# Ternary weights quantised in an earlier projection, last feed-forward joined with its normalisation, rounding split over two engines

### What is the reference?

```python
def _L3_ffn_ref(x, w_gate, w_up, w_down):
    EPS = 1e-05
    def _quant_weight(w):
        scale = jnp.mean(jnp.abs(w)) + EPS
        wq = jnp.clip(jnp.round(w / scale), -1.0, 1.0)
        return (wq, scale)
    def _quant_act(x):
        s = jnp.max(jnp.abs(x), axis=-1, keepdims=True) / 127.0 + EPS
        xq = jnp.clip(jnp.round(x / s), -128.0, 127.0)
        return (xq, s)
    def _qlinear(x, w):
        wq, ws = _quant_weight(w)
        xq, xs = _quant_act(x)
        y = jnp.einsum('bsi,oi->bso', xq, wq)
        return y * xs * ws
    gate = jax.nn.silu(_qlinear(x, w_gate))
    up = _qlinear(x, w_up)
    return _qlinear(gate * up, w_down)
...
x = x + _L3_xattn_ref(_layernorm(x, axis=-1), ctx_512, ...)
x = x + _L3_ffn_ref(_layernorm(x, axis=-1), L3_ffn_w_gate, L3_ffn_w_up, L3_ffn_w_down)
```

### What was edited?

The raw ternary weights are loaded during layer 2's causal attention, into space that is freed after layer 2's projection. `project` gets them as an argument in layer 2: its VectorE takes the sums and quantises the three weights among its additions, its TensorE takes the total, and its SyncE stores the quantised weights (bfloat16) to DRAM; layer 3's projection loads them back in place of the raw ones. `ffn_ternary_weights` goes. In layer 3 `layernorm` is no block of its own: `ffn_ternary` does the normalisation, and while VectorE is at it, TensorE and ScalarE turn the weights (six groups of eight transposes, one copy each). An activation is quantised as: VectorE takes the maximum, scale and reciprocal; ScalarE multiplies and adds `MAGIC`; VectorE takes `MAGIC` off and writes bfloat16. The clip of the activations to -128 and 127 is gone. The first gate and up projection is issued once three activation tiles are turned, Silu runs one tile further ahead, and `h` has two buffers.

```diff
-def project(K, ahead=None):
+def project(K, ahead=None, ternary=None):
...
             @block.sync
             def _(sp):
                 if ahead is not None:
                     ahead(sp)
+                if ternary is not None:
+                    for k in range(3):
+                        sp.wait_ge(ready.sem, ready.at(k + 1))
+                        sp.dma_start(K.ternary_rows[k], q[:, k, :]).then_inc(stored.sem, 16)
+                    sp.wait_ge(stored.sem, stored.at(48))
...
+                    if ternary is not None and t == 1:
+                        pe.wait_ge(rowed.sem, rowed.at(2))
+                        nc.tensor.matmul(tot[:, 0:3], ones[:, :], sums[:, :], start=True, stop=True).then_inc(total.sem, 1)
...
+                if ternary is not None:
+                    sum_rows()
                 for t in range(NT):
                     dve.wait_ge(made.sem, made.at(t + 1))
                     nc.vector.tensor_tensor(K.x[:, t, :], K.x[:, t, :], bank[:, t % 4, 0:D], ALU.add).then_inc(added.sem, 1)
+                    if ternary is not None and 1 <= t <= 3:
+                        if t == 1:
+                            scales()
+                        quantise(t - 1)
...
-                def quantise(src, tmp, out, top, scale, rscale):
+
+                def span(src, top, scale, rscale):
                     link(nc.vector.tensor_reduce(top, src, AX.X, ALU.max, apply_absolute_value=True))
                     link(nc.vector.tensor_scalar(scale, top, 1.0 / 127.0, EPS, ALU.mult, ALU.add))
-                    link(nc.vector.reciprocal(rscale, scale))
-                    link(nc.vector.tensor_scalar(tmp, src, rscale, MAGIC, ALU.mult, ALU.add))
-                    link(nc.vector.tensor_scalar(tmp, tmp, -MAGIC, 127.0, ALU.add, ALU.min))
-                    link(nc.vector.tensor_scalar(out, tmp, -128.0, None, ALU.max))
+                    nc.vector.reciprocal(rscale, scale).then_inc(ranged.sem, 1)
+
+                def whole(n, src, out):
+                    dve.wait_ge(rounded.sem, rounded.at(n + 1))
+                    return nc.vector.tensor_scalar(out, src, -MAGIC, None, ALU.add)
...
+                norm.vector(dve)
...
+                x_span(0)
                 for t in range(NT):
...
+                    if t + 1 < NT:
+                        x_span(t + 1)
+                    whole(t, xf[:, t, :], xq[:, t, :]).then_inc(xready.sem, 1)
+                    if t + 1 == EARLY:
+                        scales(0, EARLY)
+                scales(EARLY, NT)
+                front(0)
+                for t in range(NT):
+                    if t + 1 < NT:
+                        front(t + 1)
                     if t >= 2:
                         dve.wait_ge(hturned.sem, hturned.at(t - 1))
-                    quantise(h[:, :], h[:, :], hq[:, t % 2, :], hm[:, t:t + 1], hs[:, t:t + 1], hr[:, t:t + 1])
+                    whole(NT + t, h[:, t % 2, :], hq[:, t % 2, :]).then_inc(hready.sem, 1)
                     link(nc.vector.tensor_scalar(ds[:, t:t + 1], hs[:, t:t + 1], ws[:, 2:3], None, ALU.mult))
...
-                gate_up(0)
                 for t in range(NT):
-                    if t + 1 < NT:
-                        gate_up(t + 1)
+                    turn_x(t)
+                    if t == 2:
+                        gate_up(0)
+                pe.wait_ge(xkept.sem, xkept.at(NT))
+                gate_up(1)
+                for t in range(NT):
+                    if t + 2 < NT:
+                        gate_up(t + 2)
                     turn_down(t)
...
+                def round_off(n, src, out, rscale):
+                    act.wait_ge(ranged.sem, ranged.at(n + 1))
+                    nc.scalar.activation(out, src, ACT.Identity, bias=magic[:, :], scale=rscale).then_inc(rounded.sem, 1)
...
+                keep_weights(0)
+                keep_weights(1)
+                norm.scalar(act)
+                for f in range(2, 6):
+                    keep_weights(f)
+                act.wait_ge(scaled.sem, scaled.at(1))
+                for t in range(NT):
+                    round_off(t, K.xn[:, t, :], xf[:, t, :], xr[:, t:t + 1])
+                    if t:
+                        keep_x(t - 1)
+                keep_x(NT - 1)
                 silu(0)
+                silu(1)
                 for t in range(NT):
-                    if t + 1 < NT:
-                        silu(t + 1)
+                    round_h(t)
+                    if t + 2 < NT:
+                        silu(t + 2)
                     act.wait_ge(hturned.sem, hturned.at(t + 1))
                     if t >= 2:
                         act.wait_ge(downed.sem, downed.at(t - 1))
                     nc.scalar.copy(hT[:, t % 2, :, :].rearrange("p i n -> p (i n)"), tp[:, t % 2, :]).then_inc(hkept.sem, 1)
```

More of the change, by code:

```diff
@@ L1110, in attend @@
         vld[u].base += B // 2 * 16
-def project(K, ahead=None):
+def project(K, ahead=None, ternary=None):
     nc = K.nc
     made, added = K.count("pr_made"), K.count("pr_added")
+    loaded, chain, rowed, total, ready, stored = (K.count(f"tw_{n}") for n in ("loaded", "chain", "rowed", "total", "ready", "stored"))
+    links = [0]
     with ExitStack() as ctx:
@@ L1119, in project @@
         bank = ps("bank", [128, 4, 512])
+        if ternary is not None:
+            w, ws = ternary, K.ternary_scale
+            q = sb("q", [128, 3, 2048], BF16)
+            sums, rws, ones = sb("sums", [128, 3]), sb("rws", [128, 3]), sb("ones", [128, 128])
+            tot = ps("tot", [128, 512])
         with nc.Block() as block:
@@ L1134, in _, with link, sum_rows, scales @@
                     last.then_inc(made.sem, 1)
+                    if ternary is not None and t == 1:
+                        pe.wait_ge(rowed.sem, rowed.at(2))
+                        nc.tensor.matmul(tot[:, 0:3], ones[:, :], sums[:, :], start=True, stop=True).then_inc(total.sem, 1)
             @block.vector
             def _(dve):
+                def link(made):
+                    links[0] += 1
+                    made.then_inc(chain.sem, 1)
+                    dve.wait_ge(chain.sem, chain.at(links[0]))
+                def sum_rows():
+                    nc.vector.memset(ones[:, :], 1.0).then_inc(rowed.sem, 1)
+                    dve.wait_ge(loaded.sem, loaded.at(48))
+                    for k in range(3):
+                        last = nc.vector.tensor_reduce(sums[:, k:k + 1], w[:, k, :], AX.X, ALU.add, apply_absolute_value=True)
+                    last.then_inc(rowed.sem, 1)
+                def scales():
+                    dve.wait_ge(total.sem, total.at(1))
+                    link(nc.vector.tensor_scalar(ws[:, :], tot[:, 0:3], 1.0 / (128 * 2048), EPS, ALU.mult, ALU.add))
+                    link(nc.vector.reciprocal(rws[:, :], ws[:, :]))
+                def quantise(k):
+                    link(nc.vector.tensor_scalar(w[:, k, :], w[:, k, :], rws[:, k:k + 1], MAGIC, ALU.mult, ALU.add))
+                    link(nc.vector.tensor_scalar(w[:, k, :], w[:, k, :], -MAGIC, 1.0, ALU.add, ALU.min))
+                    nc.vector.tensor_scalar(q[:, k, :], w[:, k, :], -1.0, None, ALU.max).then_inc(ready.sem, 1)
+                if ternary is not None:
+                    sum_rows()
                 for t in range(NT):
@@ L1140, in _, with attend_causal @@
                     nc.vector.tensor_tensor(K.x[:, t, :], K.x[:, t, :], bank[:, t % 4, 0:D], ALU.add).then_inc(added.sem, 1)
+                    if ternary is not None and 1 <= t <= 3:
+                        if t == 1:
+                            scales()
+                        quantise(t - 1)
     made.base += NT
     added.base += NT
-def attend_causal(K, ins, qT):
+    if ternary is not None:
+        loaded.base += 48
+        chain.base += links[0]
+        rowed.base += 2
+        total.base += 1
+        ready.base += 3
+        stored.base += 48
+def attend_causal(K, ins, qT, ahead):
     nc = K.nc
@@ L1181, in _ @@
                     sp.dma_start(lat[at:at + S, :, at:at + DC], ins["lat"].rearrange("b s d -> s b d")).then_inc(latld.sem, 16)
+                ahead(sp)
             @block.gpsimd
@@ L2018, in load_ternary_weights, with load_ternary_back, ffn_ternary @@
                      ins[name].rearrange("(a p) d -> p a d", p=128)).then_inc(loaded.sem, 16)
-def ffn_ternary_weights(K, ins, gT, uT, dT, ws):
+def load_ternary_back(K, sp):
+    for k in range(3):
+        sp.dma_start(K.ternary_q[:, k, :], K.ternary_rows[k]).then_inc(K.count("tw_back").sem, 16)
+def ffn_ternary(K, q, gT, uT, dT, ws):
     nc = K.nc
-    loaded, chain, rowed, total, ready, turned, kept = (K.count(f"tw_{n}") for n in (
-        "loaded", "chain", "rowed", "total", "ready", "turned", "kept"))
+    I = 1024
+    chain, xready, xturned, xkept, gated, upped, silued, hready, hturned, hkept, downed, added, scaled, read = (
+        K.count(f"ff_{n}") for n in ("chain", "xready", "xturned", "xkept", "gated", "upped", "silued", "hready", "hturned",
```

(127 more changed lines are left out.)

### What did one profiled run look like?

One profiled execution on the slowest core, in us unless ns is written; L12 is line 12 of the kernel. 1 busy time (PEld: TensorE's weight loads), 2 busy tenths in 40 slices (PEclk: granted clock), 3 DMA queues, 4 the chain that ended last, 5 costly groups with the idle time before them and its releaser, 6 DMA issues. The chain is left out here.

```text
span 2678.1 us, 42367 instructions
## 1 busy us (share of the span) xinstructions
PE 2400.1 (90%) x14848; PEld 1661.5 (62%) x14848; DVE 1650.9 (62%) x2615; ACT 952.5 (36%) x1297; POOL 1473.0 (55%) x857
## 2 busy tenths in 40 slices
PE   5979999998899897999999889868878799999955
PEld 5645555557799895555555777766544555555542
DVE  6866777763233234677775349983667577777547
ACT  2214444442333232444444122222311244444412
POOL 2747888881355451888888124531200088888900
PEclk9989999998899898999999879986789899999977
DMA  7554444323442324343542443310000435344110
GB/s 246 195 148 99 96 108 114 87 70 115 118 118 74 113 92 92 81 108 93 119 96 55 162 106 100 98 16 17 0 1 0 92 81 119 94 109 114 37 47 14
DMA packets 112202, 244.09 MB, mean 91 GB/s; under 512 B 45654, under 2 KB 69190, under 8 KB 111264
## 3 DMA queue, kind: packets, MB, share of 16 engines
q1 hardware_dynamic: 112096, 242.67, 34.7%
HBM read 222.99 MB, written 19.64 MB: 91 GB/s over the span
## 5 line engine op out<-in xcount | busy, mean ns | idle before, releaser
L1043 DVE TENSOR_REDUCE at_mx<-at_pm 112x1 f32<-112x500 f32 x1152 | 722.1, 668 | 295.1 <-PE at_pm L855 294.7
L830 POOL TENSOR_TENSOR at_pp<-at_p 125x896 f32<-125x896 f32 x288 | 631.6, 2194 | 179.0 <-ACT at_p L1019 178.8
L1019 ACT ACTIVATE at_p<-at_sc 125x896 f32<-125x896 f32 x576 | 497.8, 915 | 604.0 <-PE at_sc L889 603.8
L900 PE MATMUL at_cx<-at_p,keys_v 125*64 125x448 f32 x2304 | 495.7, 551 | 0.0
L837 POOL TENSOR_TENSOR at_pp<-at_pp 125x896 f32<-125x896 f32 x192 | 405.8, 2114 | 11.5
L855 PE MATMUL at_pm<-keys_kr,at_qr 64*112 64x500 f32 x1152 | 292.4, 454 | 27.3 <-DVE at_mx L1043 18.7
L855 PEld LDWEIGHTS at_pm<-keys_kr,at_qr 64*112 64x112 f32 x1152 | 141.5, 174 | 225.2 <-DVE at_mx L1043 164.1
L900 PEld LDWEIGHTS at_cx<-at_p,keys_v 125*64 125x64 f32 x2304 | 140.2, 136 | 208.9 <-issue 170.4
L880 PE MATMUL at_sc<-at_qh,keys_kh 64*125 64x448 f32 x1152 | 220.5, 369 | 0.0
L889 PE MATMUL at_sc<-at_shift,at_pick 64*125 64x448 f32 x1152 | 218.5, 366 | 0.0
L882 PE MATMUL at_sc<-at_ql,keys_kh 64*125 64x448 f32 x1152 | 217.6, 365 | 0.0
(11 more groups left out here) (368 smaller groups left out, 4298.0 us busy)
## 6 DMA issues: line engine op xcount, KB each, us to landing
keys_kr<-keys_turned_high SPq DMA_DIRECT2D x96, 375.0 KB, 8.7
keys_kh<-keys_turned_high SPq DMA_DIRECT2D x96, 375.0 KB, 5.1
keys_kl<-keys_turned_low SPq DMA_DIRECT2D x96, 375.0 KB, 7.2
keys_v<-keys_roped SPq DMA_DIRECT2D x48, 375.0 KB
ex0s_cx<-choice SPq DMA_DIRECT2D x16, 448.0 KB, 4.8
keys_turned_high<-fq_th SPq DMA_DIRECT2D x8, 750.0 KB, 3.4
keys_turned_low<-fq_tl SPq DMA_DIRECT2D x8, 750.0 KB, 5.0
ex0l_cx<-choice SPq DMA_DIRECT2D x16, 336.0 KB, 4.8
```

Of the source, the lines that this page charges most:

```text
L830: nc.gpsimd.tensor_tensor(pp[:, slot, :, :], p[:, 2 * i % SLOTS, :, :], p[:, (2 * i + 1) % SLOTS, :, :], ALU.add).then_inc(paired.sem, 1)
L900: last = nc.tensor.matmul(cx[64 * z:64 * z + 64, 0, 0:W], v[:, u, c, :], p[:, c % SLOTS, z, :], start=c == 0, stop=c == KC - 1)
L1019: nc.scalar.activation(p[:, c % SLOTS, :, :], sc[0:KP, c % 2, :, 0:W], ACT.Exp).then_inc(exped.sem, 1)
L1043: nc.vector.tensor_reduce(mx3[:, u, at:at + 1], pm[0:PW, m % 2, 0:MW], AX.X, ALU.max).then_inc(maxread.sem, 1)
```

### How fast was the old version?

| what | value |
|---|---|
| median of 3 runs | 2679.85 us (2678.73 to 2680.19) |
| profiled execution, its own time | 2679.83 us |
| profiled execution, span | 2678.1 us |
| busy: TensorE matmul / weight load | 2400.1 us (90%) / 1661.5 us (62%) |
| busy: VectorE / ScalarE / GpSimd | 1650.9 us (62%) / 952.5 us (36%) / 1473.0 us (55%) |
| mean granted TensorE clock | 0.924 of full speed |

### What was expected?

VectorE was taken to set the pace in the last 95 us, where nothing overlaps across blocks. The terms 22 - 2 + 6.5 + 9 - 1.5 = 34 us gave 2646 us, 2638 to 2656 in 8 of 10 cases.

### What happened to the run time?

Run time went down by 1.4%.

| | before | after |
|---|---|---|
| median | 2680.02 us (4 runs, 2678.73 to 2680.66) | 2641.83 us (4 runs, 2639.62 to 2643.42) |
| ratio | | 0.9858, 95% interval 0.984 to 0.9875 |
| profiled execution: its own time, span | 2679.83, 2678.1 us | 2642.2, 2640.3 us |
| VectorE, ScalarE busy | 1650.9, 952.5 us | 1632.6, 963.9 us |

The kernel became faster by 38.2 us, 1.4%. To see where, the end of the kernel is cut at four starts of VectorE: the last addition of layer 3's projection (2578.76 us in the trace of before), the first activation maximum, the first product, and the last addition to the stream. For before the last three stand in the earlier trace rows.

A forecast was written before the change was run, and what follows sets the result against it.

The forecast's parts named there:

- The weight block, 22 us less 2: Layer 3's end, first weight sum to first activation maximum: 22.0 us leave the path, 2 us charged back for turning weights.
- The 2 us charged for turning the weights: Beside the normalisation: ScalarE does six copies around the square root, which may come later for it; 2 us cost.
- Layer 2's projection, 1.5 us: Quantisation should hide under TensorE; one small matmul and the last store landing about when matmuls end cost 1.5 us.
- The activation phase, 6.5 us: First activation maximum to first product: 19.2 us become an estimated 12 to 13, so 6.5 us saved.
- The other reason: Activation phase: VectorE loses two of three passes per tile to ScalarE and the dropped clip; part of 6.5 us saved.
- The loop, 9 us: First product to last addition, 45.6 us: VectorE sheds 1.45 us per tile, 10.1 over seven; 9 us counted.
- the mechanism named: Loop: VectorE sheds 0.75 and 0.69 us per tile, then TensorE becomes the next limit at about the same pace.
- the price that the prediction named: Loop: the longer prologue of two tiles takes back some of the 10.1 us; 9 us counted.
- The way to end slower: Layer 3's attention: moved work changes TensorE's granted clock; two more 67 us slices at 6 tenths cost some 65 us, about 2710.
- The slices at 6 and 7 tenths: Single TensorE clock slices the prediction placed in layer 3's long attention, where the others stand at 8 to 9 tenths.
- The smaller risks: Loop: ScalarE reloads its table between rounding and Silu each tile, or lower clock; either leaves some 20 us gain.
- The lower clock: Smaller risk that the loop runs at the lower clock, leaving a gain of some 20 us.

### Why was the prediction right?

The prediction was 2646 us in a range of 2638 to 2656; 2641.83 us was measured, 38.2 us under the kernel before. By the stretches that the change touches the gain is 36.06 us at the end less 0.46 us in layer 2's projection, 35.6 us. The remaining 2.6 us are within the interval of the ratio (33.5 to 42.9 us); in the two profiled executions 2.3 us lie ahead of layer 2's projection, where the change adds a load and takes nothing away. By its terms the prediction came to 34 us, and their misses partly cancelled: 1.9 us too little for the weight block and 1.0 too much charged in layer 2, against 1.0 too much for the activation phase and 0.4 for the loop.

The main cause is that VectorE's work on the three weights left the end of the kernel, where nothing overlapped it, for layer 2's projection, where TensorE sets the pace and VectorE had idled: VectorE's busy time there rose from 2.53 to 20.14 us, and the stretch by 0.46 us. With this one part put back in layer 3, the end of the kernel grew from 57.99 to 77.70 us, 19.7 of the 36 us gained there, and the time to 2667.32 us; with this part alone on the kernel before, the end shrank from 94.05 to 79.41 us and the time to 2663.78 us.

Point by point:

- **The weight block, 22 us less 2.** Right. From the last projection addition to the first activation maximum 29.27 us became 7.37, 21.9 less. The 2 us charged for turning the weights beside the normalisation were too many: the square root came 0.62 us later, its table load standing behind two weight copies, and a block boundary less gave most of that back.
- **Layer 2's projection, 1.5 us.** Right in kind, too large: it grew by 0.46 us, 27.08 to 27.54. The small matmul took 0.28 us, and the last store, issued at 1947.38 us, landed 2.8 us later, before the last addition at 1952.20.
- **The activation phase, 6.5 us.** It gave 5.54, and the reason given for part of it was wrong. The first gate projection moving ahead of the phase's end was counted as help. It stood in TensorE's queue ahead of four tiles' transposes, with 1.91 and 1.86 us for gate and up against 1.03 each later in the loop; ScalarE waited 2.60 us for those and VectorE 2.34 us for ScalarE. With that projection issued after all tiles the phase took 12.74 us in place of 13.68, one execution each, so here the early issue cost 0.94 us. The other reason was half right: with the rounding put back on VectorE the phase took 12.85 us, so ScalarE's share gave nothing here; what remains as the source are the dropped clip, the later passes of one tile beside the next, and the scales taken early, which no run separates.
- **The loop, 9 us.** It gave 8.62, and in kind by the mechanism named: VectorE sheds passes until TensorE's chain is the limit at about the same pace. At full pace a tile went from 5.97 to 4.33 us; its chain is four pieces of TensorE and one copy of ScalarE, 4.25 us, and VectorE is busy for 4.04. With the rounding put back on VectorE a tile took 4.87 us, so the pass of 0.75 us was worth 0.54 of the 1.64 us. The rest was not taken apart: the dropped clip is one more VectorE pass of 0.69 us per tile, and the look-ahead is in it too. That kernel's loop took 41.72 us in place of 36.94, but 2.27 of these 4.78 us stand at one tile, where VectorE waited 2.08 us for TensorE at a granted clock of 0.55. The look-ahead also has the price that the prediction named, at the loop's end: up to the seventh product (VectorE's first step of a tile) the loop lost 11.13 us, and from there to the last addition it grew by 2.51 us (9.22 to 11.73), with two tiles still to be rounded in place of one.
- **The way to end slower**, a lower clock for TensorE in layer 3's attention, did not come: from 1960 to 2540 us, which holds nearly all of it, the granted clock was 0.96 in both traces. The slices at 6 and 7 tenths that the prediction placed in that attention lie elsewhere, the 6 and the 7 next to it from 1808 to 1942 us, in layer 2's attention; from 2075 to 2544 us, in layer 3's, the slices stand at 8 and 9.
- **The smaller risks.** No table was loaded between rounding and Silu: the trace has one load before the first Silu and none in the loop. In the Trainium skill, "ScalarE: Activation LUTs", section "Table sets: the hidden batching unit", identity is among the cheap functions that stand in every set; the trace agrees, with the seven roundings and six Silus after the first running without a load. The lower clock was there only at the loop's ends: 0.54 of full speed in its first 5.2 us and 0.50 in its last 8.2, 1.00 in the 23.6 us between. The kernel before had 0.54 for the first 12.4 us of its loop.

### What carries over to other kernels?

Work on weights that depends on nothing in the stream belongs wherever its engine idles under another's limit, even at the price of a store and a load: 19 us of VectorE cost 0.46 us there. Move passes to a second engine only where the first one sets the pace: the shared rounding was worth 0.54 us in each full-pace tile of the loop, and nothing in the activation phase, where the wait for ScalarE took the place of the work. And look at what an early issue stands ahead of in an engine's queue: a ready projection put before transposes that others needed lengthened the phase by 0.94 us here, one execution each.

### What did the runs show of the hardware that was not expected?

- Rounding is dearer on ScalarE than on VectorE: 1.24 us against 0.75 us for 128x1024, 0.60 against 0.35 for 128x256. It pays because ScalarE had room: it is busy for 3.27 us of a loop tile's 4.33. The Trainium skill, "ScalarE: Activation LUTs", section "What ACT_TABLE_LOAD costs", gives 186 ns + 0.833 ns per element, and 93 ns for each per-partition operand. With a scale and a bias that is an estimate of 1,225 and 585 ns; the trace's 1,240 and 600 ns agree.
- Stretches that the change leaves alone, or almost alone, differ from kernel to kernel by more than some effects studied here. The first one below runs from after the last addition of layer 0's projection to the first of layer 1's; none of these kernels changes anything there. The second runs from after the last addition of layer 1's projection to the first of layer 2's; added there are only the raw weights' load and, at its very end, their sums, which hold the first addition back by 0.3 us.

| kernel (one execution each) | first stretch, us | clock | second stretch, us | clock |
|---|---|---|---|---|
| kernel before, with early quantisation alone | 842.5 | 0.95 | 415.4 | 0.84 |
| changed, first gate projection after all tiles | 845.5 | 0.95 | 417.7 | 0.84 |
| before | 845.5 | 0.95 | 419.4 | 0.82 |
| changed kernel | 839.2 | 0.96 | 422.2 | 0.82 |
| changed, quantisation back in layer 3 | 848.8 | 0.94 | 422.7 | 0.81 |
| changed, rounding back on VectorE | 842.2 | 0.96 | 426.1 | 0.80 |

  In each stretch the lengths go with the granted TensorE clock and not with the change: in the second one the two kernels that add nothing there (before, and the one with the quantisation back in layer 3) lie among the others. So the kernel with the quantisation back in layer 3 took 29.2 us more than the changed kernel in its profiled execution, though its end was only 19.7 us longer: 9.6 us lie in the first stretch. This is why the stretches, not the totals, carry the readings above. Why the granted clock differs there stays open.
- TensorE's clock at the loop's start differed between two kernels that differ only in when the first gate projection is issued. Issued early, TensorE idled 2.98 us before the second one, and the granted clock in the next 5.2 us was 0.54, near the lower of its two levels; issued late, TensorE idled 0.93 us there and the clock was 1.00. The idle time does not decide it alone: in the kernel before TensorE also idled 0.93 us there, and the clock was 0.54 in the 12.4 us that followed. Each is one execution, and the cause stays open.
